# Projection of q and the second-bias term made in routing, and another order of sequences, gathers and additions

**Trace summary.** The page is one execution under the profiler, slowest core; times in us unless marked ns, Lnnn a source line. Parts: engine busy times, 40 slices in busy tenths (PEclk is TensorE's granted clock), DMA queues, the critical chain, the costliest instruction groups (busy, mean ns, idle before and its releaser), DMA issues.

```text
span 780.8 us, 18663 instructions
## 1 busy us (share of the span) xinstructions
PE 658.7 (84%) x5190; PEld 581.1 (74%) x5190; DVE 678.7 (87%) x1858; ACT 525.2 (67%) x1451; POOL 516.7 (66%) x516
## 2 busy tenths in 40 slices
PE   0415645389998999999999999997999999999996
PEld 0314434268897898989898999996888888888885
DVE  5779999958886999999999988885889998888888
ACT  1648868426226998988899988995577755555554
POOL 0077777777777777777357777305777777777770
PEclk9999999999999999999999999999999999999999
DMA  7912244572115776777677787753223333333221
GB/s 250 351 72 93 90 176 179 194 262 95 62 69 177 222 220 220 217 224 218 190 208 221 222 231 222 209 172 116 66 82 92 92 93 83 85 82 82 69 70 50
DMA packets 99232, 119.62 MB, mean 153 GB/s; under 512 B 16704, under 2 KB 84416, under 8 KB 99008
## 3 DMA queue, kind: packets, MB, share of 16 engines
q1 hardware_dynamic: 82752, 84.90, 34.3%
q0 software_dynamic: 16384, 33.59, 14.2%
HBM read 58.39 MB, written 60.03 MB: 152 GB/s over the span
## 4 chain that ended last, share of the span: by engine, by line
PE 35%; POOL 33%; issue 16%; DVE 10%; ACT 3%; DMA 1%; DVEq 0%; SPq 0%; POOLq 0%
POOL expert_rows L422 33%; PE bank L737 7%; PE ob L844 6%; PE kvb L834 5%; PE bank L837 5%; DVE xres L1146 5%; PE bank L827 3%; PE kvb L712 2%; PE ob L753 2%; DVE xin L1103 1%; PE bank L762 1%; DVE tiles_c L1103 1%; PE ob L780 1%; PE bank L707 1%; PE ob L782 1%
## 5 line engine op out<-in xcount | busy, mean ns | idle before, releaser
L422 POOL DMA_INDIRECT expert_rows<-xr,sidx x256 | 260.9, 1019 | 118.3 <-issue 80.7
L440 POOL DMA_INDIRECT xr<-expert_out,gidx x128 | 126.1, 985 | 54.2 <-issue 38.7
L440 POOL DMA_INDIRECT W<-expert_out,gidx x96 | 98.2, 1023 | 64.2 <-ACT wslot L577 35.3
L844 PEld LDWEIGHTS ob<-wslot,tiles_c 128*128 128x128 f32 x768 | 110.3, 191 | 16.5 <-DVE tiles_c L1200 3.1
L844 PE MATMUL ob<-wslot,tiles_c 128*128 128x128 f32 x768 | 117.3, 275 | 0.0
L834 PE MATMUL kvb<-tiles_a,wslot 128*128 128x256 f32 x384 | 114.9, 381 | 0.8 <-issue 0.8
L1189 DVE TENSOR_SCALAR tiles_b<-kvb,wslot 128x256 f32<-128x256 f32 x192 | 92.7, 483 | 26.2 <-PE kvb L834 25.8
L837 PE MATMUL bank<-tiles_a,wslot 128*128 128x256 f32 x384 | 114.2, 379 | 0.0
L577 ACT ACTIVATE wslot<-W 128x386 f32 x192 | 100.1, 522 | 0.3 <-issue 0.3
L1192 DVE TENSOR_SCALAR tiles_c<-bank,wslot 128x256 f32<-128x256 f32 x192 | 92.8, 483 | 0.0
L583 ACT ACTIVATE tiles_a<-bank 128x256 f32<-128x256 f32 x192 | 73.4, 383 | 25.6 <-PE bank L837 18.2
(11 more groups left out here) (164 smaller groups left out, 1403.3 us busy)
## 6 DMA issues: line engine op xcount, KB each, us to landing
xin<-expert_rows SPq DMA_DIRECT2D x192, 128.0 KB
expert_out<-yo SPq DMA_DIRECT2D x192, 128.0 KB
expert_rows<-zeros SPq DMA_DIRECT2D x66, 128.0 KB, 18.3
W<-weights SPq DMA_DIRECT2D x1, 6176.0 KB, 19.0
spill<-xc SPq DMA_DIRECT2D x16, 320.0 KB, 2.2
expert_rows<-xr,sidx POOLq DMA_INDIRECT x256
out<-xres SPq DMA_DIRECT2D x16, 256.0 KB
xc<-spill SPq DMA_DIRECT2D x14, 256.0 KB
```

The costliest lines, as they stand in the source:

```text
L422: pool.indirect_dma_start(out=xs[g][:, :], out_offset=bass.IndirectOffsetOnAxis(ap=sidx[:, n:n + 1], axis=0), in_=xr[:, s * L + t * E:s * ...
L440: pool.indirect_dma_start(out=yg[s % GATHERED][:, c * E:(c + 1) * E], out_offset=None, in_=yd[s // GSEQ][:, :], in_offset=bass.IndirectOff ...
L844: m = pe.matmul(YB[q % 2][:, i * E:(i + 1) * E], hid[q % 2][:, i * P:(i + 1) * P], wslot[q][:, 2 * FF:2 * FF + E], start=True, stop=True)
```

**Starting point.**

| what | value |
|---|---|
| median of 3 runs | 781.69 us (781.65 to 782.14) |
| profiled execution, its time and span | 782.59 us, 780.8 us |
| busy PE, DVE, ACT, POOL | 84%, 87%, 67%, 66% |
| last scatter of the chain of waits | 378.70 us, 0.96 us |
| busy in 383 to 536 us (153 us) | PE 152.89, DVE 134.41, ACT 137.43, POOL 80.89 |
| busy in 614 to 633 us (19 us) | PE 18.34, DVE 18.90, ACT 14.21, POOL 14.74 |
| busy in 768 to 781 us (13 us) | PE 4.97, DVE 9.84, ACT 5.26, POOL 0.00 |

**Reference program.**

```python
xn = _layernorm(x)
# attention, 16 heads of 8, causal, no softmax
q, k, v = split(xn @ W_qkv.T); q, k = elu(q) + 1, elu(k) + 1
out = causal_sum(q, k, v) / max(causal_sum(q, k), 1e-6)
att = out @ W_out.T
# experts
t = xn * rsqrt(mean(xn * xn) + EPS) * norm_scale
g = t @ gate_w.T + gate_b
vals, idx = top_k(g, 4); w = softmax(vals)
combine = zeros(T, 32).at[arange(T)[:, None], idx].add(w)
h = _swiglu(einsum('th,efh->tef', t, w1) + b1) * combine[:, :, None]
ffn = einsum('tef,ehf->th', h, w2) + combine @ b2
return x + att + ffn
```

**Patch.** The projection of q is made in routing and stored to `spill` behind `xn` (512 columns in place of the 128 of `combine`). The residual, `xn` and the bias term are added up in one PSUM bank in routing, so that `project_out` has no bias products. Attention takes the sequences in `ORDER`, 14 and 15 first, straight from SBUF. The running sum of the states is made by TensorE in PSUM (6 products in place of 3) and not by VectorE (2 additions). Gathers and additions have orders of their own. A few VectorE instructions of routing have other forms.

```diff
-APART = 2
+ORDER = (SEQS - 2, SEQS - 1, *range(SEQS - 2))
+GATHER_ORDER = (*range(GSEQ), SEQS - 2, SEQS - 1, *range(GSEQ, SEQS - 2))
+FINISH_ORDER = (0, 1, 2, SEQS - 2, 3, SEQS - 1, *range(4, SEQS - 2))
...
-        def weighed_in(s):
-            k = 2 * (s - EARLY)
-            return range(max(min(k - 1, s - 1), 0), min(k + 1, s))
-
         def finished_in(s):
-            return weighed_in(s - 1)
+            return {EARLY: (0, 1), EARLY + 1: (2,), EARLY + 2: (SEQS - 2, 3), EARLY + 3: (SEQS - 1, 4)}.get(
+                s, (s - 3,) if s > EARLY + 3 else ())
...
-            for s in range(SEQS):
-                if s % GSEQ == 0:
+            for j, s in enumerate(GATHER_ORDER):
+                if j % GSEQ == 0:
                     for q in range(UNROLL):
-                        pool.wait_ge(y_stored[q], 16 * (BODIES * (s // GSEQ + 1) + 1))
-                if s == HELD:
+                        pool.wait_ge(y_stored[q], 16 * (BODIES * (j // GSEQ + 1) + 1))
+                if j == HELD:
                     pool.wait_ge(w_ready, TILES)
...
 # ScalarE, attention
                 k_sums(s, s % 2)
-                for j in weighed_in(s)[:1]:
+                for j in finished_in(s)[:1]:
                     weigh(j)
...
                 denominators_T(s)
-                for j in weighed_in(s)[1:]:
+                for j in finished_in(s)[1:]:
                     weigh(j)
-            weigh(SEQS - 1)
+            weigh(FINISH_ORDER[-1])
...
 # TensorE, routing
+                pe.wait_ge(pq_ready, s + 1)
+                pe.matmul(PQB[:, :], prm[:, P_Q:P_Q + E], xc[u][:, 0:L], start=True, stop=True).then_inc(pq_done, 1)
+            def residual(s, u):
+                pe.wait_ge(res_ready, s + 1)
+                pe.matmul(RESB[:, :], ident, cols(xres, s, L), start=True, stop=False, skip_group_check=True)
+                for t in range(TPS):
+                    pe.matmul(RESB[:, t * E:(t + 1) * E], xc[u][:, t * P:(t + 1) * P], ident, start=False, stop=False,
+                              skip_group_check=True)
+                pe.wait_ge(ct_ready, ready(s))
+                pe.matmul(RESB[:, :], ct[u], b2blk.rearrange("p t e -> p (t e)"), start=False, stop=True,
+                          skip_group_check=True).then_inc(res_done, 1)
...
 # TensorE, attention
                 for i in range(TPS - 1):
-                    m = pe.matmul(QB[:, i * OV:(i + 1) * OV], kf[u][:, i * P:(i + 1) * P], vx[u][:, i, 0:OV],
-                                  start=True, stop=True)
+                    for j in range(i + 1):
+                        m = pe.matmul(SB[:, i * OV:(i + 1) * OV], kf[u][:, j * P:(j + 1) * P], vx[u][:, j, 0:OV],
+                                      start=(j == 0), stop=(j == i))
...
-                    pe.matmul(OB[:, t * P:(t + 1) * P], attT[:, t * P:(t + 1) * P], prm[:, P_OUT:P_OUT + E],
-                              start=True, stop=False)
-                    m = pe.matmul(OB[:, t * P:(t + 1) * P], xn_of(s)[:, L:SK], b2blk[:, t, :], start=False, stop=True)
+                    m = pe.matmul(OB[:, t * P:(t + 1) * P], attT[:, t * P:(t + 1) * P], prm[:, P_OUT:P_OUT + E],
+                                  start=True, stop=True)
...
-                if more:
-                    pe.wait_ge(sm_ready, s + 1)
-                    project_q(s + 1, 1 - u)
...
 # VectorE, attention
-                   headmask.unsqueeze(1).broadcast_to([P, TPS - 1, OV]), ALU.mult).then_inc(own_ready, 1)
-                for i in range(1, TPS - 1):
-                    dve.wait_ge(own_ready, s * (TPS - 2) + i)
-                    TT(sm[u][:, i, :], sm[u][:, i, :], sm[u][:, i - 1, :], ALU.add
-                       ).then_inc(own_ready if i < TPS - 2 else sm_ready, 1)
+                   headmask.unsqueeze(1).broadcast_to([P, TPS - 1, OV]), ALU.mult).then_inc(sm_ready, 1)
...
             normalise(SEQS - 1)
-            for k in range(SUMS):
-                finish(SEQS - 2, k)
             finish_first(SEQS - 1)
             for k in range(SUMS):
-                finish(SEQS - 1, k)
+                finish(FINISH_ORDER[-1], k)
```

More of the change, by code:

```diff
@@ L47 @@
 OV = E + 1
-SK = L + P
+SK = 2 * L
 EPS = 1e-5
@@ L123, in build @@
         roots = sb("roots", [P, T])
-        sc = sb("sc", [P, 6, T])
-        RSTD, NB, RR, NBR, ONER, R2 = range(6)
+        sc = sb("sc", [P, 5, T])
+        RSTD, NB, RR, NBR, R2 = range(5)
         xn = pair("xn", [P, L])
@@ L164, in build @@
         yo = [yos[:, q * (FT * E // P):(q + 1) * (FT * E // P)] for q in range(UNROLL)]
+        kcs = sb("kcs", [P, L])
+        rdT = sb("rdT", [P, L])
+        attT = sb("attT", [P, L])
         rq, eq = xn
         rk, ekx = (o[:, :, :].rearrange("p c n -> p (c n)") for o in oh)
+        b2blk = rdT[:].rearrange("p (t e) -> p t e", t=TPS)
+        ct = [attT[:, u * P:(u + 1) * P] for u in range(SLOTS)]
         yg = [buf[:, u * TPS * TOPK * E:(u + 1) * TPS * TOPK * E]
               for buf, n in ((xr, HELD - 1), (routing, 1), (W, GATHERED - HELD)) for u in range(n)]
-        xa = [slots[:, i * SK:(i + 1) * SK] for i in range(APART)]
         qf, kf = ([buf[:, u * L:(u + 1) * L] for u in range(SLOTS)] for buf in (tiles_a, tiles_b))
@@ L185, in build @@
         ob = ctx.enter_context(nc.psum_tensor("ob", [P, 2, 512], F32))
-        TB, GB, CTB, RB = bank, [kvb[:, 0, :], kvb[:, 1, :]], bank4, [ob[:, 0, :], ob[:, 1, :]]
+        TB, GB, RB = bank, [kvb[:, 0, :], kvb[:, 1, :]], [ob[:, 0, :], ob[:, 1, :]]
+        CTB = [kvb[:, i, P:2 * P] for i in range(2)]
+        RESB, PQB = bank4
         XTB, GLB, LNB, YB = bank, [kvb[:, 0, :], kvb[:, 1, :]], bank4, [ob[:, 0, :], ob[:, 1, :]]
-        QB, CB, AB, NB_T, OB = bank[0], bank[1], bank4, ob[:, 0, :], ob[:, 1, :]
+        SB, CB, AB, NB_T, OB = bank[0], bank[1], bank4, ob[:, 0, :], ob[:, 1, :]
         def sems(names):
@@ L215, in build @@
         xc_loaded = [sem(f"xc_loaded{u}") for u in range(2)]
-        comb_loaded = [sem(f"comb_loaded{u}") for u in range(2)]
-        xa_loaded = [sem(f"xa_loaded{i}") for i in range(APART)]
+        q_loaded = [sem(f"q_loaded{u}") for u in range(2)]
         yg_loaded = [sem(f"yg_loaded{v}") for v in range(GATHERED)]
-        q_done, kvp_done, rq_step, rk_step = sems("q_done kvp_done rq_step rk_step")
+        kvp_done, rq_step, rk_step = sems("kvp_done rq_step rk_step")
         v_ready, qf_ready, kf_ready, kv_ready = sems("v_ready qf_ready kf_ready kv_ready")
-        (own_ready,) = sems("own_ready")
         s_done, sm_ready, kc_done, kcs_ready, pk_ready = sems("s_done sm_ready kc_done kcs_ready pk_ready")
@@ L228, in build @@
         (fin_stored,) = sems("fin_stored")
-        LN_STEPS, TOP_STEPS, TAB_STEPS = 16, 9, 10
+        LN_STEPS, TOP_STEPS, TAB_STEPS = 16, 11, 10
         AHEAD = 2
@@ L328, in _ @@
                     store_xc(i * 2 + u, u)
-            for s in range(APART):
-                sp.wait_ge(spilled[s % 2], 16 * (s // 2 + 2))
-                sp.dma_start(xa[s], spill[s * P:(s + 1) * P, :]).then_inc(xa_loaded[s], 16)
             sp.wait_ge(pads_ready, 1)
-            with sp.Fori(GSEQ // 2, SEQS // 2) as i:
+            with sp.Fori(GSEQ // 2, SEQS // 2 - 1) as i:
                 for u in range(2):
@@ L336, in _ @@
                     pad(sp, mybir.EngineType.SP, 0, (i * 2 + (u - GSEQ)) * (NE // GSEQ), NE // GSEQ, pads_done[0])
+            for j in range(GSEQ - 2, GSEQ):
+                pad(sp, mybir.EngineType.SP, 0, j * (NE // GSEQ), NE // GSEQ, pads_done[0])
             sp.wait_ge(pads_ready, 2)
@@ L339, in _, with load_xn, load_q @@
                 pad(sp, mybir.EngineType.SP, 1, k * PADS, PADS, pads_done[1])
[L341 to L349, removed]
+            def load_xn(p):
+                sp.wait_ge(kvp_done, p - 1)
+                sp.dma_start(xc[p % 2][:, 0:L], spill[ORDER[p] * P:(ORDER[p] + 1) * P, 0:L]).then_inc(xc_loaded[p % 2], 16)
+            def load_q(p):
+                sp.wait_ge(qf_ready, p - 1)
+                sp.dma_start(xc[p % 2][:, L:SK], spill[ORDER[p] * P:(ORDER[p] + 1) * P, L:SK]).then_inc(q_loaded[p % 2], 16)
             def store_fin(s):
-                sp.wait_ge(fin_step, (s + 1) * SUMS)
+                sp.wait_ge(fin_step, (FINISH_ORDER.index(s) + 1) * SUMS)
                 sp.dma_start(out_d[:, s * TPS:(s + 1) * TPS, :],
@@ L356, in _ @@
             for u in range(2):
[L357 to L360, removed]
+                sp.wait_ge(spilled[u], 16 * (SEQS // 2))
+            for p in range(SLOTS, EARLY + SLOTS):
+                load_q(p)
+                load_xn(p)
             def move(load, store):
@@ L379, in _ @@
             LAG = 2
[L380 to L383, removed]
             sp.wait_ge(cs_done, EARLY * HALVES)
@@ L394, in _ @@
                     move((g, i + LAG), (g, i))
-            for s in range(SEQS):
[L396 to L405, removed]
+            for i in range(BODIES - LAG, BODIES):
+                move(None, (GROUPS - 1, i))
+            for p in range(EARLY, SEQS):
```

(78 more changed lines are left out.)

44 lines of the change are left out of this document (21 added, 23 removed).

**Predicted.** Scatters and expert tiles bound the kernel before the last attention, then TensorE, over 95% busy; the change adds VectorE's waits. 781.7 + 40 + 20 - 10 - 3 = 828 us, less a little for overlap: 825 us, 808 to 836.

**After the run.** Run time went up by 6.6%.

The changed kernel takes 833.71 us, the median of 4 runs (831.31 to 835.79), against 781.67 us (780.37 to 782.14). The ratio is 1.066, 95% interval 1.0633 to 1.0687: slower by 52 us. The profiled execution took 835.79 us, its span is 834.0 us, 53.2 us more than the span of before.

What follows compares the result with a forecast made beforehand.

Steps and rivals of the forecast that it cites:

- Ahead of the last attention: Before the last attention, bound by GpSimd's scatters and the expert tiles: the work moved in and out of routing changes under 2 us.
- The long wait: Turn 6, VectorE's additions of sequence 14: its gathers land about 619 us, weighing takes 4.8 us, so VectorE resumes 40 us late.
- What lies ahead of the long wait costs nothing: Up to turn 6: the waits of turn 4's pair and the gains up to there disappear in the wait for sequence 14.
- The short waits: Turns 4, 6 and 7, pairs weighed and added together: about 5 us at first addition, 7 at fifth; about 20 us behind turn 6's wait.
- The savings: Attention without bias products and q's projection, with three added state products: 1.1 us a sequence net; 9 turns give 10 us.
- tail: End of the kernel, after the last attention: one sequence's additions move out of it, giving back 2.8 us.
- an overlap of the short waits with TensorE's work: Attention turns with pairs: the summed 828 us comes out a little less if the short waits overlap with TensorE's work.
- The strongest way to be wrong: Turn 6: sequence 14's gathers land before their turn or work hides the wait; only savings stand, about 766 us; faster 5%.

**Why the prediction was right.**

**The main cause, shown.** The kernel became 52 us slower because VectorE is told to add finished sequences before they are ready: one before its gathers have landed, and others in the very turn in which ScalarE weighs them. (Turn n is the attention of the n-th sequence, counted from 0; turns 4 to 15 follow the expert tiles. A turn that finishes two sequences has eight additions, and the fifth is the first of the second sequence.) With the weighing and the additions put back to turns in which their data are ready, and every other part of the change kept, the kernel took 783.33 us against 782.4 us before, a ratio of 1.0009 (0.999 to 1.0029), where the changed kernel takes 833.71 us. The loss has two parts: with the gathers of sequences 14 and 15 made earlier and nothing else it took 818.27 us, with sequences 3 and 4 weighed one turn earlier and nothing else 814.95 us, and with both 797.22 us. The forecast was 825 us (808 to 836), slower, for this reason.

**Ahead of the last attention.** The forecast put less than 2 us there. The first gather into the weights' buffer, which waits for the last tile to take its weights, starts at 533.52 us, and at 533.19 us before: nothing has moved, as forecast.

**The long wait.** The forecast said: sequence 14 is added in turn 6, its gathers stand ninth and are through at 617.0 us, they land at 619 us and are weighed in 4.8 us, so VectorE resumes at 624 us. In the trace they are through at 617.49 us, the weighing starts at 619.11 us, and VectorE resumes at 623.99 us. Its place before, the first addition of that turn, was at 585.90 us, not at the 584 us of the forecast: 38.1 us late, forecast 40. With 14 and 15 gathered earlier and nothing else, its wait there fell from 19.81 to 4.10 us and the time by 15.4 us.

**What lies ahead of the long wait costs nothing.** The forecast let the waits of turn 4, and the gains up to there, disappear in it. With the additions of turn 4 moved away VectorE's two waits there were gone, the one of turn 6 grew from 19.81 to 35.02 us, and the time was 832.2 us.

**The short waits: mechanism right, size too small.** A pair weighed and added in the same turn stops VectorE twice. The forecast was 5 us at the first addition and 7 us at the fifth, and 20 us for those behind the long wait. Measured behind it were 11.04 us (turn 6, fifth), 3.27 and 10.48 us (turn 7, first and fifth), 24.8 us. From VectorE's first addition in turn 6 to the start of turn 8 the kernel needs 65.2 us (623.99 to 689.22 us) where it needed 35.6 us before (585.90 to 621.49 us): 29.6 us more, where the forecast had 19 (20 less one turn's saving). The waits are 24.8 us of it. The other 4.8 us were not taken apart; VectorE's short waits for TensorE, 0.15 to 1.74 us each, sum to 3.9 us in this stretch. The term that was sized too small is the price of a fifth-addition wait, 7 us: that is about what it costs with TensorE at its full clock. After the idle time TensorE's granted clock is at 0.50 in 614 to 633 us, the lower of its two levels (1.2 in place of 2.4 GHz), and the passes that the chain runs through cost twice as much:

```profile
596.53 1.06 PE L758 MATMUL bank<-cst,xin 128*128 128x128 f32 x8
...
626.06 2.07 PE L758 MATMUL bank<-cst,xin 128*128 128x128 f32 x8 [20.66 <-DVE xin L1117]
```

These rows are TensorE's timeline in the changed kernel: the same 8 passes take 1.06 us before the long wait and 2.07 us after it. With extra products in TensorE's gaps the fifth-addition waits of turns 4 and 7 fell to 7.56 and 7.50 us, close to the 7 us of the forecast. That kernel took 828.32 us; GpSimd was some 3 us ahead in its profiled execution, and from VectorE's first addition in turn 6 to the start of turn 8 it needed 60.0 us in place of 65.2. With the additions of turn 4 moved away the clock came back earlier in turn 6 (0.97 in 627 to 633 us, where the changed kernel has 0.50 in 629 to 635 us) and the wait of its fifth addition was 8.13 us in place of 11.04. With sequences 3 and 4 weighed one turn earlier the fifth-addition waits of turns 6 and 7, 21.5 us, were gone, and 18.8 us of the time with them.

The Trainium skill, "TensorE: Matmul & The Clock Gate", section "What's actually happening", says that the throttled state is the default and that activity releases it, to twice the rate; the trace agrees, with 1.06 against 2.07 us. By that page the clock is a consequence of TensorE's waiting.

**The savings: real, larger than forecast, and not enough.** The forecast gave each turn 1.1 us for the bias products and the projection of q, less the added state products. A turn behind the waits takes 17.41 us against 19.29 us, 1.9 us less. Over four turns TensorE's busy time fell by 74.25 - 69.54 = 4.7 us, 1.2 us a turn, close to the forecast; what the sum had left out is its idle time, which fell from 2.95 us to 0.16 us in four turns, 0.7 us a turn. By the groups of the same stretches, 1.5 us of the idle time before stood ahead of the output products and 1.5 us ahead of the prefix products that wait for VectorE's outer products, each in four turns; after, both are at 0.2 us or less. Which of the removed instructions ended it was not taken apart. From turn 8 to the end the kernel gained 14.5 us (159.3 us before from 621.49 us, 144.8 us after from 689.22 us), where 11.7 us were forecast (8 turns of 1.1 us and 2.8 us of tail).

**The sum.** 38.1 + 29.6 - 14.5 = 53.2 us, the difference of the two spans. Forecast were 40 + 20 - 10 - 3 = 47 us, and a point some 3 us below that for an overlap of the short waits with TensorE's work. (781.7 + 47 is 828.7 us, not the 828 of the forecast.) An overlap of that size is there, as taking 21.5 us of these waits away gave back 18.8 us, but the waits were longer by more than it. Against the forecast sum, the stretch with the short waits adds some 11 us, and the long wait and the savings take some 5 us off again. So it is in part luck, two errors of opposite sign, that the result lies only 5 us above the sum.

**The strongest way to be wrong** was that the gathers land in time, or that their wait is hidden; then 766 us. Neither came about, and the 766 us would have been missed as well. With weighing and additions put back attention did end at 764 us, but the kernel at 782.6 us of span: the last gather is issued at 769.63 us, and weighing, adding and storing its sequence follow. The 766 us left GpSimd's pace out; in none of the orders that were tried did the moved work make the kernel faster than before.

**What to carry to other kernels.**

When one engine delivers pieces at its own pace and others consume them in program order, write down for each piece when it lands and in which turn it is asked for; a piece asked for too early stops the engine that asks and those that wait for it, and its price can be read off the two timelines before anything is built. Here it resumed 38.1 us late, and 40 were forecast. Waits ahead of such a wait were free (14.3 us of them, 832.2 against 833.71 us), and waits behind it cost nearly their full length (18.8 us for 21.5). Those that left TensorE idle were 2.5 to 3 us longer, as it went on at half its clock. Before work is taken out of a loop, look for what else ends at nearly the same time: here the gathers, for whose last sequence VectorE waited 12.95 us once attention was faster.

**What the runs showed of the hardware that was not expected.**

The pace of GpSimd's gathers varies with the same work. From the first gather into the weights' buffer to the last of 176 it took 229.2 us in the kernel before (533.19 to 762.42 us), 229.6 us in the changed kernel (533.52 to 763.16 us), 229.6 us with the extra products (532.31 to 761.91 us), and 235.1 us with weighing and additions put back (534.51 to 769.63 us). A busier VectorE and TensorE beside it do not explain this by themselves: from 536 to 764 us they were busy for 202.0 and 214.4 us in the kernel before, and for 205.0 and 214.6 us in the one that took 235.1 us. Single gathers take 0.94 us at the least and up to 2.11 us. What lengthens them was not tested, and with one trace of each kernel it is open whether the pace belongs to the kernel or to the execution. Where these gathers set the end, as in the last of the four, it is worth some 5 us.
